# Modulation columns of an adaLN block: one-column TensorE matmuls replaced by VectorE row sums, with new engine orders

**Profiler page.** How to read it: one execution, slowest core, us unless ns; L and a number is a source line. 1 busy time by engine, 2 the same in 40 slices (tenths; PEclk the granted TensorE clock), 3 DMA queues, 4 the chain that set the end, 5 groups by cost and what they waited for, 6 DMA issues and landing times.

```text
span 1034.8 us, 17805 instructions
## 1 busy us (share of the span) xinstructions
PE 979.9 (95%) x5508; PEld 824.4 (80%) x5508; DVE 888.7 (86%) x2106; ACT 743.7 (72%) x1543; POOL 780.1 (75%) x758
## 2 busy tenths in 40 slices
PE   5999999999999999999999999999999999997787
PEld 5787887798779987898688877997789878986555
DVE  4777899988998899989998999889998999896525
ACT  2555778777878788778777887878877887877320
POOL 4696469856997599958995799669985999568800
PEclk9968999999999999999999999999999999999989
DMA  8211100011001100110001000110012002102002
GB/s 296 98 41 42 61 2 1 22 45 38 1 2 42 62 1 2 32 57 16 1 22 52 32 1 22 36 47 1 1 42 63 1 1 69 45 21 73 1 0 82
DMA packets 20158, 38.18 MB, mean 37 GB/s; under 512 B 3288, under 2 KB 6752, under 8 KB 20064
## 3 DMA queue, kind: packets, MB, share of 16 engines
q1 hardware_dynamic: 20064, 37.04, 11.0%
HBM read 34.94 MB, written 2.10 MB: 36 GB/s over the span
## 4 chain that ended last, share of the span: by engine, by line
PE 60%; DVE 21%; issue 10%; ACT 6%; POOL 1%; DMA 1%; DVEq 0%; SPq 0%; ACTq 0%; POOLq 0%
DVE proj_f L1251 7%; PE bank L1570 7%; PE ring L1534 7%; PE ring L1554 6%; PE ring L1555 6%; PE ring L1556 6%; PE bank L1446 5%; PE bank L1447 5%; PE bank L1448 5%; DVE prob L1264 4%; PE bank L1593 4%; PE bank L1594 3%; PE bank L1497 3%; DVE w_f L1251 3%; DVE acc L1289 2%
## 5 line engine op out<-in xcount | busy, mean ns | idle before, releaser
L930 POOL TENSOR_SCALAR prob<-prob,inv_sum 128x1024 f32<-128x1024 f32 (+7 forms) x256 | 192.3, 761 | 143.4 <-DVE inv_sum L1275 139.0
L1069 ACT ACTIVATE prob<-prob,neg_max 128x1024 f32<-128x1024 f32 (+7 forms) x256 | 197.5, 775 | 56.9 <-DVE neg_max L1307 55.7
L1314 DVE TENSOR_TENSOR pt_lo<-bank,pt_hi 128x512 fp32r<-128x512 f32 x288 | 196.8, 684 | 26.2 <-ACT pt_hi L977 24.8
L977 ACT ACTIVATE pt_hi<-bank 128x512 fp32r<-128x512 f32 x288 | 170.8, 594 | 47.3 <-PE bank L1570 27.5
L1534 PE MATMUL ring<-h_hi,w_hi 128*128 128x512 f32 x384 | 167.1, 435 | 10.6 <-DVE proj_f L1251 8.4
L1570 PE MATMUL bank<-ident,prob 128*128 128x128 f32 x1152 | 173.0, 274 | 2.3 <-DVE pt_lo L1314 1.9
L1570 PEld LDWEIGHTS bank<-ident,prob 128*128 128x128 f32 x1152 | 138.6, 140 | 40.6 <-DVE pt_lo L1314 11.8
L1534 PE MATMUL ring<-h_lo,w_hi 128*128 128x512 f32 x384 | 157.1, 409 | 0.0
L1307 DVE CUSTOM_DVE_ANT_0 prob<-ring,mask 128x512 f32<-128x512 f32 (+5 forms) x256 | 135.4, 532 | 22.3 <-PE ring L1556 22.0
L1251 DVE SCALAR_TENSOR_TENSOR proj_f<-ring,scales,proj_f 128x512 f32<-128x512 f32 x192 | 142.3, 741 | 12.0 <-PE ring L1534 8.4
L1554 PE MATMUL ring<-k_hi,q_hi 128*128 128x512 f32 (+5 forms) x384 | 141.2, 368 | 2.2 <-POOL q_lo L881 1.8
(11 more groups left out here) (161 smaller groups left out, 2174.7 us busy)
## 6 DMA issues: line engine op xcount, KB each, us to landing
w_int<-in_qkv_w SPq DMA_DIRECT2D x28, 384.0 KB, 3.0
w_int<-in_o_w SPq DMA_DIRECT2D x32, 256.0 KB, 2.7
acc<-in_mod_t SPq DMA_DIRECT2D x12, 512.0 KB, 3.7
prob<-in_hid SPq DMA_DIRECT2D x4, 512.0 KB, 5.6
out_x<-acc SPq DMA_DIRECT2D x8, 256.0 KB, 2.1
cos_s<-in_hid SPq DMA_DIRECT2D x4, 256.0 KB, 2.8
sin_s<-in_hid SPq DMA_DIRECT2D x4, 256.0 KB, 3.4
w_int<-in_qkv_w SPq DMA_DIRECT2D x6, 128.0 KB, 7.4
```

What stands on the lines that cost most here:

```text
L930: ins = pool.tensor_scalar(probs(t, g), probs(t, g), inv_sum[:, u:u + 1], 1.0, ALU.mult, ALU.mult)
L1069: ins = act.activation(probs(t, h + i), probs(t, h + i), ACT.Exp, bias=neg_max[:, u:u + 1], scale=-1.0, accum_out=row_sum[:, u:u + 1])
L1314: dve.tensor_tensor(pt_lo[:, u, :], pt_ps[u][:, :], f32(pt_hi[:, u, :]), ALU.subtract).then_inc(pt_lo_done, 1)
```

**Timings so far.**

- median of three runs: 1036.8 us (1035.57 to 1039.3)
- profiled execution: time, span: 1036.63 us, 1034.8 us
- TensorE matmul busy: 979.9 us (95%)
- VectorE busy: 888.7 us (86%)
- ScalarE busy: 743.7 us (72%)
- GpSimd busy: 780.1 us (75%)
- granted TensorE clock, mean: 0.981

**Task.**

```python
mod = (_silu(L0_c) @ L0_wmod).reshape(1, 6, 1, -1)
sa, ca, ga, sb, cb, gb = (mod[:, i] for i in range(6))
ga = (2 * (ga >= 0) - 1) * jnp.maximum(jnp.abs(ga), 0.25)     # gb likewise
h = _layernorm(x) * (1 + ca) + sa
x = x + ga * attention(h, scales_q, ..., qw_o)                # causal, rotary, 32 heads of 128
h = _layernorm(x) * (1 + cb) + sb
x = x + gb * ffn(h, W_base, b_base, W_router, A, B)           # dense and 8 low-rank experts, top 2
```

**Change tried.** The host lays `wmod` out with outputs on the partition and inputs along the row, and `c` is broadcast to all partitions, so that silu is computed on 128x512. Each column of a modulation vector is a `tensor_tensor_reduce` on VectorE in place of four one-column matmuls, and the result is written straight to `mod_col`. The last TensorE transposes of block 3, which waited for the third column block, are no longer split off. The first weights' pieces are loaded ahead of the first codes; `scales` has two buffers. The scheduler has new costs, preferences and a rule for TensorE tasks whose input arrived just before (`NEAR`, `LATE`, `SETTLE`), so that the orders on all engines are new throughout.

```diff
-    work.add("pe", 0.43, "turn_rest", 0, 0, [("turn_x", ST - 1, 0, 0), ("column_out", 0, KT - 2, 0)])
...
-            table.add("pe", 1.8, "columns", b, c, before, arrival)
-            if b == 0 or c == KT - 1:
-                table.add("dve", 0.08, "column_out", b, c * (b == 0), [("columns", b, c, 0)])
...
+            arrival = MOD_ARRIVAL + 1.3 * c if b == 0 else 26.5 + 1.3 * c if b == 1 else 0
+            table.add("dve", 1.22, "columns", b, c, [("columns", b - 1, c, 0) if b else ("silu", 0, 0, 0)], arrival)
...
+    also(0, ("max", 1, 0), ("columns", 2, KT - 1))
+    also(0, ("codes_o", 0, 0), ("columns", 1, KT - 1))
...
-PREFERENCE, LEAD = 21.1, 1
...
+NEAR, LATE, SETTLE = 0.45, 0.085, 52.4
+PREFERENCE, LEAD = 30, 20.9
...
+            wrong = preference if engine == "pe" and (x[1] in filling) != behind else 0
+            return -way[x] - favour(x) + wrong + (SETTLE if engine == "pe" and crossed[x] > start - NEAR else 0)
...
+        if engine == "pe" and crossed[x] > free[engine] - NEAR:
+            cost += LATE
...
+        mod_w = [acc_flat[:, 2 * H * c:2 * H * (c + 1)].rearrange("p (v k) -> p v k", v=2) for c in range(KT)]
+        c_row, silu_row = prob_13[:, 0:H], prob_13[:, H:2 * H]
...
-            first_codes(0)
             for c in range(KT):
                 mod_piece(0, c)
+            first_codes(0)
             first_codes(1)
...
+            def columns(b, c):
+
+                dve.wait_ge(mod_loaded[c], 16 * (b + 1))
                 for v in range(2):
...
+                    ins = dve.tensor_tensor_reduce(out=mod_w[c][:, v, :], in0=mod_w[c][:, v, :], in1=silu_row, scale=1.0,
+                                                   scalar=float(b < 2 and v), op0=ALU.mult, op1=ALU.add,
+                                                   accum_out=mod_col[:, 2 * b + v, c:c + 1])
                 ins.then_inc(mod_cols_done, 1)
...
-                for v in range(2):
-                    for kt in range(KT):
-                        mm = pe.matmul(mod_at(b, c)[v], mod_w[c][:, v, kt, :], silu[:, kt:kt + 1], start=kt == 0, stop=kt == KT - 1)
-                mm.then_inc(mod_ps, 1)
```

More of the change, by code:

```diff
@@ L104, in reader @@
         return ("combine" if b % KT else "first_part"), a, b, back
-    work.add("dve", 0.1, "scales", 0, 0, [("combine", PROJ - 1, 2 * KT - 1, 1)])
+    work.add("dve", 0.12, "scales", 0, 0, [("combine", PROJ - 1, 2 * KT - 1, 2), ("codes", 1, 0, 1)])
     for h in range(REP):
@@ L117, in group_tasks @@
                 u = KT * c + kt
-                work.add("pe", 0.475, "project", j, u, [reader(user_before(("project", j, u))), ("codes", kt, 0, 0)])
-            work.add("act", 0.5, "first_part", j, KT * c, [("project", j, KT * c, 0), ("scales", 0, 0, 0), room])
+                work.add("pe", 0.46, "project", j, u, [reader(user_before(("project", j, u))), ("codes", kt, 0, 0)])
+            work.add("act", 0.57, "first_part", j, KT * c, [("project", j, KT * c, 0), ("scales", 0, 0, 0), room])
             for kt in range(1, KT):
                 u = KT * c + kt
-                work.add("dve", 0.62, "combine", j, u, [("project", j, u, 0), ("first_part", j, KT * c, 0)])
+                work.add("dve", 0.66, "combine", j, u, [("project", j, u, 0), ("first_part", j, KT * c, 0)])
     for i in range(ROPES):
@@ L125, in group_tasks @@
         work.add("dve", 0.95, "rotate", j, c, [("combine", j, KT * c + KT - 1, 0), ("swap", j - 1, c, 0) if j else ("turn", ORDER[0], ORDER[0], 1)])
[L126 to L129, removed]
+        work.add("act", 1.29, "swap", j, c, [("rotate", j, c, 0)] + [("rot_sum", j - 1, c, 0)] * (j >= 1))
+        work.add("pool", 2.6, "rot_sum", j, c, [("swap", j, c, 0)])
+        work.add("act", 0.54, "rot_high", j, c, [("rot_sum", j, c, 0)])
+        work.add("pool", 1.35, "rot_low", j, c, [("rot_high", j, c, 0)])
     for c in range(VT):
@@ L137, in group_tasks @@
         room = ("turn", ORDER[p - 4], ORDER[p - 4], 0 if p >= 4 else 1)
-        work.add("pe", 3 * 0.463e-3 * max(256, b - a), "scores", t, u,
+        work.add("pe", 3 * 0.46e-3 * max(240, b - a), "scores", t, u,
                  [reader(user_before(("scores", t, u))), ("rot_low", h + 1, 1, 0), room])
-        work.add("dve", 0.11 + 1.17e-3 * (b - a), "max", t, u, [("scores", t, u, 0)])
+        work.add("dve", 0.08 + 1.03e-3 * (b - a) + 0.06 * (a > 0), "max", t, u, [("scores", t, u, 0)])
     for t, h in UNITS:
         m, n = heads(t), heads(t) * (t + 1) * P
-        work.add("act", 0.27 * m + 0.87e-3 * n, "exp", t, h, [("max", t, (h + m) * 2 // m - 1, 0)])
+        work.add("act", 0.28 * m + 0.83e-3 * n, "exp", t, h, [("max", t, (h + m) * 2 // m - 1, 0)])
         work.add("dve", 0.08, "inverse", t, h, [("exp", t, h, 0)])
-        work.add("pool", 0.24 * m + 0.84e-3 * n, "norm", t, h, [("inverse", t, h, 0)])
+        work.add("pool", 0.24 * m + 0.83e-3 * n, "norm", t, h, [("inverse", t, h, 0)])
     for i, (t, kb) in enumerate(KEYS):
@@ L148, in group_tasks @@
         bank = ("low", *KEYS[i - 2], 0) if i >= 2 else ("v_low", i, 0, 0)
[L149 to L152, removed]
+        work.add("pe", 0.432, "turn", t, kb, [bank, ("norm", t, REP - heads(t), 0)])
+        work.add("act", 0.49, "high", t, kb, [("turn", t, kb, 0)] + [("values", *KEYS[i - 2], 0)] * (i >= 2))
+        work.add("dve", 0.6, "low", t, kb, [("high", t, kb, 0)])
+        work.add("pe", 0.69, "values", t, kb, [("low", t, kb, 0), ("v_low", 1, 0, 0)] + [("ctx_low", last, 0, back)] * first)
         if kb == t:
@@ L155, in group_tasks @@
             room = ("out", p - 2, len(OUTS) - 1, 0) if p >= 2 else ("out", p + 2, len(OUTS) - 1, 1)
-            work.add("act", 0.55, "ctx_high", t, 0, [("values", t, t, 0), room])
-            work.add("dve", 0.66, "ctx_low", t, 0, [("ctx_high", t, 0, 0)])
+            work.add("act", 0.49, "ctx_high", t, 0, [("values", t, t, 0), room])
+            work.add("dve", 0.6, "ctx_low", t, 0, [("ctx_high", t, 0, 0)])
     for p in range(PAIRS):
@@ L161, in group_tasks @@
             engine, kind = (("dve", "add"), ("act", "add"))[c]
-            work.add("pe", 0.48, "out", p, u, [("ctx_low", ORDER[2 * p + 1], 0, 0), before] + [("codes_o", h, 0, 0)] * (p == 0))
+            work.add("pe", 0.46, "out", p, u, [("ctx_low", ORDER[2 * p + 1], 0, 0), before] + [("codes_o", h, 0, 0)] * (p == 0))
             if c == 0:
-                work.add("dve", 0.72, "add", p, u, [("out", p, u, 0)])
+                work.add("dve", 0.78, "add", p, u, [("out", p, u, 0)])
             else:
                 room = [("sum", p, u - 4, 0) if u >= 4 else ("sum", p - 1, u + len(OUTS) - 4, 0) if p else ("sum", PAIRS - 1, u + len(OUTS) - 4, 1)]
-                work.add("act", 0.6, "add", p, u, [("out", p, u, 0)] + room)
-                work.add("pool", 1.27, "sum", p, u, [("add", p, u, 0)])
+                work.add("act", 0.71, "add", p, u, [("out", p, u, 0)] + room)
+                work.add("pool", 1.26, "sum", p, u, [("add", p, u, 0)])
     return work
@@ L176 @@
             "low_ffn": "codes_o"}
-LOAD, LOADED = 5.0, ("codes_o", "scales", "codes", "high_ffn")
+LOAD, LOADED = 5.0, ("codes_o", "scales", "codes", "high_ffn", "columns")
 DEPTH = 2
@@ L202, in second_layernorm_tasks @@
     work["affine", ORDER[0], 1][2].append(("codes_o", REP - 1, 0, 0))
-X_ARRIVAL, MOD_ARRIVAL = (5.5, 7.7, 9.9, 12.1), 15.4
-CODES_ARRIVAL, ROPE_ARRIVAL, CONSTANTS = (13.2, 23.1, 28.6, 29.7, 30.8, 32.0), 27.5, 32.5
+X_ARRIVAL, MOD_ARRIVAL = (6.4, 7.9, 9.4, 10.9), 12.2
+CODES_ARRIVAL, ROPE_ARRIVAL, CONSTANTS = (17.6, 18.4, 22.0, 22.8, 23.6, 24.4), 21.2, 25.5
 def first_layernorm_tasks(work):
@@ L213, in first_layernorm_tasks @@
         work.add("pe", 0.43, "turn_x", t, 0, [("normed", t, 0, 0)])
-    work.add("pe", 0.43, "turn_rest", 0, 0, [("turn_x", ST - 1, 0, 0), ("column_out", 0, KT - 2, 0)])
     for kt in range(KT):
-        turned = [("turn_rest", 0, 0, 0)] if kt == KT - 1 else [("turn_x", ST - 1, 0, 0)]
-        work.add("act", 0.5, "x_affine", kt, 0, [("column_out", 0, kt, 0), ("turn_x", ST // 2 - 1, 0, 0)])
+        work.add("act", 0.67, "x_affine", kt, 0, [("columns", 0, kt, 0), ("turn_x", ST // 2 - 1, 0, 0)])
         work.add("act", 0.53, "x_high", kt, 0, [("x_affine", kt, 0, 0)])
[L219 to L222, removed]
+        work.add("act", 0.67, "x_high", kt, 1, [("columns", 0, kt, 0), ("turn_x", ST - 1, 0, 0)])
+        work.add("dve", 0.7, "x_full", kt, 0, [("x_high", kt, 1, 0)])
+        work.add("dve", 0.6, "x_low_a", kt, 0, [("x_high", kt, 0, 0)])
+        work.add("pool", 1.27, "x_low_b", kt, 0, [("x_high", kt, 1, 0), ("x_full", kt, 0, 0)])
 LAST = NKV - 1
@@ L248, in program_tasks @@
     first_layernorm_tasks(table)
-    table.add("act", 0.3, "silu_exp", 0, 0, (), 2.5)
-    table.add("dve", 0.5, "silu", 0, 0, [("silu_exp", 0, 0, 0)])
+    table.add("act", 0.6, "silu_exp", 0, 0, (), 3.0)
+    table.add("dve", 2.0, "silu", 0, 0, [("silu_exp", 0, 0, 0)])
     table.add("act", 0.3, "constants", 0, 0, (), CONSTANTS)
@@ L253, in program_tasks @@
```

(149 more changed lines are left out.)

16 lines of the change are left out of this document (6 added, 10 removed), and 9 rows, old and new, of the table TILE_FAVOUR.

**Forecast.** The prediction took TensorE, through its one-column matmuls, to bound the opening. It counted 12 us gained there and 4 us from the new orders, and forecast 1021 us, between 1007 and 1034 us.

**After the run.** Change in run time: +0.31%.

The changed kernel takes 1040.22 us (median; 1038.3 to 1041.07), the kernel before 1037.71 us in the same series, fifteen runs each. The ratio is 1.0031, with a 95% interval of 1.002 to 1.0042; two runs of the kernel before (1051.15 and 1054.13 us) fell in a slower state of the chip and are left out of it. The changed kernel is slower by 0.3%, where 1021 us had been forecast. The profiled execution has a span of 1036.5 us, against 1034.8 us. It took 1038.3 us, the shortest of the fifteen, so its span shows it about 2 us faster than its median.

The account below looks back on a forecast made before the run.

Parts of the forecast that it names:

- the opening: Stretch before the first score maximum: put at 12 us shorter, as VectorE takes over the one-column matmuls from TensorE.
- The one-column matmuls bound the opening; 31 us leave TensorE.: First 140 us: TensorE's one-column matmuls carry 22.2% of the chain of waits, 31 us, all of which leaves TensorE.
- A row sum costs 0.75 us, 24 at most 18 us.: VectorE in the opening: 24 products with a row result over 512 columns cost at most 18 us, 12 in later sets.
- The projections can begin 8 to 10 us earlier.: Start of the undisturbed projections, after 33.4 us before: four row-sum pairs during the layer norm bring it 8 to 10 us forward.
- Twelve halves at 3.6 us and the later sets at 12 us, begun at 26 us, end near 82 us; the floor of the gain is 3 to 5 us.: VectorE's combining and rotating in the opening: 56 us with later sets, last combining near 82 instead of 85.3 us.
- Idle VectorE time can take more: 12 us.: VectorE, busy 11.86 of 20 us from 60 to 80, can absorb more work; the opening's gain is put at 12 us.
- The new orders may earn 4 us.: Steady part: new orders may close some of TensorE's 2.2 us idle per 100 us; 4 us counted, mostly uncertain.
- The slower outcome: Orders idle TensorE 12 us more over eight groups, opening gains only 4 us: about 1045 us; chance of slower 0.10.

**Why the prediction was wrong.**

**The main cause.** The kernel did not become faster because the work went from TensorE to an engine that then bounds the opening (all that comes before the first score maximum), and cost as much there. The 24 row sums take 25.9 us of VectorE's time with their read-outs (1.11 us mean each), and silu on 128x512 another 4.5 us: 30.4 us for the 31 us of one-column matmuls that left TensorE. VectorE is then busy for 77.81 of the 80 us from 10 to 90 us (54.21 before), and the first score maximum comes 6.7 us later. About 7 us of this is standing still behind GpSimd: with nothing changed but the silu row read from PSUM by the later sixteen sums, these fell from 19.8 us to about 10.9 (16 x 0.68), the first maximum came 7.3 us earlier, and the kernel took 1033.11 us instead of 1040.22.

**The step that failed** is the opening: 12 us shorter in the forecast, 6.7 us longer in the trace. It rested on VectorE taking up the row sums at 18 us, partly in its idle time. The rest of the span, for which 4 us of gain had been counted, became 5.0 us shorter. The price of a row sum is only a part of the failure: with sixteen of the sums at 0.68 us the opening was still only 0.6 us shorter than before.

**"The one-column matmuls bound the opening; 31 us leave TensorE."** Right: TensorE is busy for 48.64 of those 80 us, against 77.38. It was no measure of the gain.

**"A row sum costs 0.75 us, 24 at most 18 us."** This term was mis-sized: 25.9 us. The price came from the score maximum, which reads one input from PSUM. The row sums read both from SBUF, and the rotations of the kernel before, also with two inputs in SBUF, already ran from 0.68 to 1.74 us. That spread was to be seen:

```profile
L1264 DVE TENSOR_TENSOR prob<-proj_f,sin_s x64: 676/926/1741, 38.5 to 854.7; 128x512 f32<-128x512 f32 x64
```

The traces agree with the Trainium skill, page "SBUF — State Buffer", section "Who interferes with whom": a VectorE instruction with two SBUF inputs contends with a GpSimd instruction that reads SBUF, and one with at most one SBUF input does not, as long as it runs outside the modes that use two ports. Here that is 0.66 to 1.75 us with two, 0.67 to 0.69 us with one.

**Silu was left out of the sum.** On 128x4 it took 0.5 us. On 128x512 the three operations take 0.43, 3.35 and 0.69 us, ahead of the layer norm on the same engine, whose first statistics start at 9.30 us instead of 6.54. No run tried silu by itself.

**"The projections can begin 8 to 10 us earlier."** TensorE's projections run without gaps from 31.45 us on (until the first wait for VectorE, at 35.7) instead of 36.02, 4.6 us earlier. From 10 to 33 us VectorE is busy for 22.27 of 23 us with layer norm, sums and low parts one after the other (12.24 before).

**"Twelve halves at 3.6 us and the later sets at 12 us, begun at 26 us, end near 82 us; the floor of the gain is 3 to 5 us."** The first group's last combining ended at 93.1 us instead of 87.8. The halves themselves took less than the 44 us put down, 38.7 us (36 combinings of 0.74 us and ten rotations of 1.19; the values' two halves are not rotated). But the start came 5 us late, the later sums took 19.3 us instead of 12, and the signs of the gates, which stood in no sum, 3.4 us: 31.5 + 38.7 + 19.3 + 3.4 is 93 us. No floor can be had from undisturbed prices on an engine that becomes the bound one.

**"Idle VectorE time can take more: 12 us."** GpSimd was left out here. Before the change it was busy for 9.77 of the 10 us from 50 to 60 with the rotations, at the pace of TensorE with its one-column blocks (7.5 us for two halves). With the later sums cut to 16 of their 512 inputs the chain of waits went through GpSimd at 8.6 us for two halves, and the first maximum was only 3.0 us earlier than before. So the 12 us put down for the opening were not there even with two thirds of the sums nearly taken out.

**"The new orders may earn 4 us."** The size came near by luck. Behind the opening the changed kernel is 5.0 us shorter than the kernel before. With the scheduler settings of the kernel before put back, it was still 4.3 us shorter there, so the new settings earn 0.7 us: 4.0 us up to the last combining of the last group, less 3.3 lost in the tail behind it. In the opening they earn 1.3 us. What earned the other 4.3 us no run shows. By the medians, 1040.95 us with the old settings and 1040.22 us with the new, they earn 0.7 us in all, less than the runs scatter. The slower outcome was sought in the orders; it lay in the opening. What in the settings makes the tail longer was not tried.

**What stays open.** TensorE's granted clock is 0.70 over the 80 us from 10 to 90, against 0.85 before; from 40 to 50 us, where TensorE is busy for 6.72 of 10 us, it stands at 0.50, the lower of its two levels. It was 0.79 with the silu row in PSUM and 0.81 with the later sums shortened, so a part of what these two runs gained may come by way of the clock. No run separates that.

**What to carry to other kernels.**

Moving work off the bounding engine is worth what the next engine leaves: add the moved time to each engine's busy time in that stretch, and look at the second and third engine too. Here VectorE went from 54 to 78 of 80 us, and GpSimd's rotations stood right behind. Take the price of a VectorE instruction from one whose inputs lie in the same memories: with two in SBUF beside a busy GpSimd, 0.66 us became up to 1.75 us. Where a PSUM bank is free, putting the operand that is used again and again there is a small edit; here it brought 1040.22 us down to 1033.11 us, from 0.3% slower than the kernel before to 0.4% faster by the medians (1036.85 us before).

**What the runs showed of the hardware.**

A VectorE instruction with both inputs in SBUF that meets a GpSimd instruction waits for it whatever its own size: 16 elements on each partition took 1.00 us instead of 0.17, and the gates' 128x8 operations 1.12 and 1.20 us instead of 0.17. One input in SBUF is not always safe: the scaling of the query scales, a `tensor_scalar` on 128x16, took 0.87 us in the changed kernel at 47.16 us, up to 48.03, when a GpSimd instruction that ran from 46.73 to 48.00 us was done, and 0.17 us at 4.49 us:

```profile
4.49 0.17 DVE L1232 TENSOR_SCALAR scales<-scales 128x16 f32<-128x16 f32 x1 [4.49 <-DMA scales<-in_qkv_s]
...
47.16 0.87 DVE L1232 TENSOR_SCALAR scales<-scales 128x16 f32<-128x16 f32 x1
```

GpSimd loses too: its 128x512 low parts take 1.27 us undisturbed and up to 1.74 beside VectorE's row sums and rotations.

The reciprocal of 128x512 on VectorE takes 3.35 us, 7.8 times the 0.43 us of the addition just before it. The Trainium skill, page "VectorE: DVE Perf Modes", section "First, the fixed hardware budget", says that it divides iteratively with a repeat count of 8. The trace shows that it is several times as dear as an addition, but one size does not show the count: against the product just behind it (0.69 us) it is 4.9 times.
